# A fused decoder layer on one core: the first batch's work in another order on all engines

### What does this kernel compute?

```python
def act_quant(x):
    scale = jnp.max(jnp.abs(x)) / 448.0
    return (x / scale).astype(jnp.float8_e4m3fn), scale
# 1: attention, 16 heads of 16 channels, x is (4, 256, 256)
q, k, v = split_heads(x @ W_qkv)
q8, qs = act_quant(q); k8, ks = act_quant(k); v8, vs = act_quant(v)
attn = softmax(q8 @ k8.T * (qs * ks) / 4.0)
x = layernorm(x + (attn @ v8 * vs) @ W_out + b_out)
# 2: adjacency from ctx (4, 256, 64); the x of (1) is adj_raw
sim = (ctx @ Wq.T) . (ctx @ Wk.T) / 16          # (4, 256, 256)
mask = sim >= (76th largest of each row)
A = sigmoid(sim) * mask;  A = (A + A.T) / 2
x = layernorm(x + (1 - gamma) * x + gamma * A)  # gamma = sigmoid(gamma_raw)
# 3: 8 experts, the best two of each token, and a shared one; hidden 128 each
x = layernorm(x + sum_e w[t, e] * down_e(silu(gate_e(x)) * up_e(x)) + sgate * shared(x))
```

### What does the change do?

The start of the kernel, up to the first x2, is put in another order on all engines:

- The maximum of the last query/key product is read from PSUM ahead of ScalarE's copy; the scaling of queries and keys waits for their reciprocals alone; the first product of the values moves behind the products that spread the scale.
- The query-side scores of a batch run in another order: the two row tiles of a head pair come behind each other, `kmask` is awaited by head pair instead of by half of the heads, and the quantized queries of batches 0 and 1 by half.
- Row maxima of batch 0 start between the maxima of the values; a round of top-k and the rounders of queries 1 and values 0 move behind eight of these maxima or further. Part of the transpositions of weights and similarities 2 and 3 move in between the exponentials of batch 0.
- The rounders of batch 2's keys and queries, one pair of steps over both before, are two pairs: keys before batch 0's heads are read out, queries behind x2. Two rounds of batch 1's top-k move ahead of batch 0's first hidden product.
- Twelve constant products between the key scores of batch 1 and two behind the transposition of x2 are left out; the transposition of the router's weights moves behind the projection.

```diff
--- before.py
+++ after.py
...
         plan(("cq", 1), "SA0")
-        plan(("sim", 2), "ST0")
-        plan(("sim", 3), "ST0")
         early = [("xt", 0), ("xt", 1), ("qk", 0), ("qk", 1), ("xt", 2), ("xt", 3)]
-        early += [("qk", n) for n in range(2, 8)] + [("v", n) for n in range(4)] + [("wt", n) for n in range(NWG)]
+        early += [("qk", n) for n in range(2, 8)] + [("v", n) for n in range(4)]
+        early += [("wt", n) for n in (0, 1, 2, 3, 8, 9)] + [("sim", 2), ("sim", 3)] + [("wt", n) for n in (4, 5, 7, 6)]
         for n, key in enumerate(early):
...
-        km_done = [sem(f"kmask_half{u}_written") for u in range(2)]
+        km_done = [sem(f"kmask_pair{hp}_written") for hp in range(HG // 2)]
...
                     sp.dma_start(kmask[HD * hh:HD * (hh + 1), b % 2, hh:NH:HG, :],
-                                 k8[HD * hh:HD * (hh + 1), :, :]).then_inc(km_done[hh // 4], 16)
+                                 k8[HD * hh:HD * (hh + 1), :, :]).then_inc(km_done[hh // 2], 16)
 
...
             on_grid(1, 1)
+            pool.wait_ge(rounders_done[0], 2)
+            on_grid(0, 2)
             on_grid(1, 0)
-            on_grid(0, 2)
 
...
                 pool.tensor_tensor(x_sb[:, t, :], x_sb[:, t, :], bout[:], ALU.add).then_inc(bias_added, 1)
+            pool.wait_ge(rounders_done[1], 3)
             on_grid(1, 2)
+            on_grid(2, 1)
             def low_weights(first, last):
...
                 if b == 0:
-                    on_grid(2, 1)
                     inv_std(0, 1)
...
 
-                act.wait_ge(scales_done, 2 if kind < 2 else 3)
+                act.wait_ge(scales_done, 1 if kind < 2 else 3)
                 if b >= 1:
...
             for n in range(2, 8):
+                if n == 7:
+                    act.wait_ge(last_peak, 1)
                 qk_out(n)
...
                     tanh_sim(0)
-            values_out(0)
             similarities(1)
...
             scale_qkv(0, 0)
-            for n in range(1, 4):
-                values_out(n)
+            values_out(0)
+            context_q(1)
+            weigh_sim(0)
+            values_out(1)
             scale_qkv(1, 1)
-            context_q(1)
+            values_out(2)
+            values_out(3)
+            weights_out(0)
+            scale_qkv(1, 0)
+            weights_out(1)
+            weights_out(2)
+            scale_qkv(0, 2)
+            weights_out(3)
+            weights_out(8)
+            weights_out(9)
+            maxima_out(0, 0)
+            exponentials(0, 0, 2)
+            weights_out(4)
+            exponentials(0, 2, 3)
             similarities(2)
-            scale_qkv(1, 0)
+            exponentials(0, 3, 4)
             similarities(3)
-            weigh_sim(0)
-            for n in range(6):
-                weights_out(n)
-            scale_qkv(0, 2)
-            for n in range(6, NWG):
-                weights_out(n)
-            maxima_out(0, 0)
-            exponentials(0, 0, 6)
+            exponentials(0, 4, 5)
+            weights_out(5)
+            weights_out(7)
+            exponentials(0, 5, 6)
+            weights_out(6)
+            exponentials(0, 6, 7)
             maxima_out(0, 1)
-            exponentials(0, 6, 8)
+            exponentials(0, 7, 8)
             weights_out(NWG)
...
             exponentials(0, 12, 14)
-            weights_out(NWG + 3)
+            scale_qkv(1, 2)
+            scale_qkv(2, 1)
             exponentials(0, 14, NH)
+            maxima_out(1, 0)
             weights_out(NWG + 4)
-            gates_out()
-            scale_qkv(1, 2)
             attended(0, 1)
-            maxima_out(1, 0)
             scale_wout()
...
 
-                if second:
-                    scale_qkv(b + 2, 1)
-                    scale_qkv(b + 2, 0)
                 if b == 0:
...
                     attention_across(0)
+                    weights_out(NWG + 3)
                     exponentials(1, 2, 4)
+                    scale_qkv(2, 0)
                     maxima_out(1, 1)
+                    gates_out()
                     exponentials(1, 4, 8)
...
                 else:
+                    if second:
+                        scale_qkv(b + 2, 1)
+                        scale_qkv(b + 2, 0)
                     if nxt:
...
                 for i in range(first, last):
-                    g, t, hp = i // (2 * HG // 2), (i // (HG // 2)) % 2, i % (HG // 2)
+                    g, t, hp = i // (2 * HG // 2), i % 2, i // 2 % (HG // 2)
                     h = g * HG + 2 * hp
...
                 hf, kind, g = n // 4, (n // 2) % 2, n % 2
+                if n == 7:
+                    src = full(dve, ("qk", n))
+                    dve.tensor_reduce(amax[:, kind, 2 * hf + g:2 * hf + g + 1], src[:, :], AX.X, ALU.max,
+                                      apply_absolute_value=True).then_inc(last_peak, 1)
+                    break
                 m = abs_max(kind, 2 * hf + g, ("qk", n), qkraw[:, kind, g, hf * 512:(hf + 1) * 512])
...
             after(m)
+            dve.wait_ge(last_peak, 1)
             dve.tensor_reduce(amax3[:, 0:2], amax[:, 0:2, :], AX.X, ALU.max).then_inc(amax_done, 1)
...
             dve.tensor_scalar(gdiag[:, :], ident[0:2, 0:2], gmax[:, 0:1], None, ALU.mult).then_inc(gmax_done, 1)
-            m = abs_max(2, 0, ("v", 0), vraw[:, 0:2, :].rearrange("p t c -> p (t c)"))
             src = full(dve, ("mx", 1))
...
             quantize_first()
+            m = abs_max(2, 0, ("v", 0), vraw[:, 0:2, :].rearrange("p t c -> p (t c)"))
             m = abs_max(2, 1, ("v", 1), vraw[:, 2:4, :].rearrange("p t c -> p (t c)"))
             m = abs_max(2, 2, ("v", 2), vraw[:, 4:6, :].rearrange("p t c -> p (t c)"))
+            row_maxima(0, 0, 1)
             m = abs_max(2, 3, ("v", 3), vraw[:, 6:8, :].rearrange("p t c -> p (t c)"))
...
             dve.tensor_reduce(amax3[:, 2:3], amax[:, 2, :], AX.X, ALU.max).then_inc(amax_done, 1)
+            row_maxima(0, 1, 2)
             src = full(dve, ("mx", 2))
             release(dve.tensor_reduce(gmaxv[:, :], src[0:1, 0:P], AX.X, ALU.max), ("mx", 2))
-            rounders(1, 1)
+            row_maxima(0, 2, 3)
             src = full(dve, ("mx", 3))
...
             dve.reciprocal(inv3[:, 2:3], scale3[:, 2:3]).then_inc(scales_done, 1)
+            rounders(1, 1)
+            row_maxima(0, 3, 8)
+            split_maxima(0, 0)
+            rounders(0, 2)
+            rounders(1, 0)
+            row_maxima(0, 8, NSF)
+            split_maxima(0, 1)
             topk_rounds(0, 6, 7)
-            row_maxima(0, 0, 1)
-            rounders(1, 0)
-            row_maxima(0, 1, 9)
-            split_maxima(0, 0)
-            row_maxima(0, 9, 12)
-            rounders(0, 2)
-            row_maxima(0, 12, NSF)
-            split_maxima(0, 1)
             row_maxima(1, 0, 2)
...
             rounders(1, 2)
-            row_maxima(1, 11, 13)
+            rounders(2, 1)
+            row_maxima(1, 11, 12)
 
...
                     heads_out(0)
-                    row_maxima(1, 13, NSF)
+                    row_maxima(1, 12, NSF)
                     split_maxima(1, 1)
-                    rounders_of_queries_and_keys(2)
                     residual1(0)
...
                     norm2(0)
+                    rounders(2, 0)
                     topk_rounds(1, 0, 2)
...
                 if b == 0:
-                    topk_rounds(1, 2, cuts[2])
+                    topk_rounds(1, 2, 5)
                 if nxt and not second:
...
                     if b == 0:
-                        topk_rounds(1, (3, 4, 6, 7, 8)[f], (4, 6, 7, 8, 9)[f])
+                        topk_rounds(1, (5, 5, 6, 7, 8)[f], (5, 6, 7, 8, 9)[f])
                     elif second and f + 1 < NP2:
...
                 if first == 0:
-                    if b < 2:
-                        pe.wait_ge(quantized[0], 2 * (b + 1))
-                    else:
+                    if b >= 2:
                         pe.wait_ge(q_moved, 16 * 4 * (b - 1))
...
                 for i in range(first, last):
-                    g, t, hp = i // (2 * HG // 2), (i // (HG // 2)) % 2, i % (HG // 2)
+                    g, t, hp = i // (2 * HG // 2), i % 2, i // 2 % (HG // 2)
                     u = hp // 2
-                    if g == 0 and t == 0 and hp % 2 == 0:
-                        pe.wait_ge(km_done[u], 16 * 4 * (b + 1))
+                    if g == 0 and t == 0:
+                        pe.wait_ge(km_done[hp], 16 * 2 * (b + 1))
+                        if b < 2 and hp % 2 == 0:
+                            pe.wait_ge(quantized[0], 2 * b + u + 1)
                     h = g * HG + 2 * hp
...
 
-            values(0)
+            similarities(1)
             great_transpose(0, amax3[:, 0:2])
-            similarities(1)
             context_across(1)
...
             end_fill(pe.matmul(dst[:, 0:2], ones[0:2, :], gdiag[:, :], start=True, stop=True), ("mx", 1))
+            values(0)
+            context_q(1)
             for n in range(1, 4):
                 values(n)
```

(85 more changed lines are left out.)

### Where does the old version spend its time?

The page is one execution under the profiler, slowest core; times in us unless marked ns, Lnnn a source line. Parts: engine busy times, 40 slices in busy tenths (PEclk is TensorE's granted clock), DMA queues, the critical chain, the costliest instruction groups (busy, mean ns, idle before and its releaser), DMA issues.

```text
span 235.3 us, 4072 instructions
## 1 busy us (share of the span) xinstructions
PE 216.1 (92%) x1380; PEld 157.7 (67%) x1380; DVE 183.9 (78%) x568; ACT 119.0 (51%) x211; POOL 94.6 (40%) x99
## 2 busy tenths in 40 slices
PE   7999997879989899799899999998998999999991
PEld 2554765736555568567656777875566999889980
DVE  6299689999989869999999889988965878562123
ACT  2444465789896871118965644667734411224100
POOL 8400037649045540432441526268292245122621
PEclk9999999999999999999999999999999999999999
DMA  4799100000000016000001060000000600006001
GB/s 136 248 356 307 62 8 14 24 0 3 0 3 5 19 29 202 0 0 3 1 24 28 0 221 29 0 1 0 3 0 20 207 22 1 3 24 223 4 0 45
DMA packets 12207, 13.39 MB, mean 57 GB/s; under 512 B 2445, under 2 KB 11418, under 8 KB 11674
## 3 DMA queue, kind: packets, MB, share of 16 engines
q1 hardware_dynamic: 12186, 13.13, 18.0%
HBM read 11.18 MB, written 1.09 MB: 52 GB/s over the span
## 4 chain that ended last, share of the span: by engine, by line
PE 45%; DVE 5%; ACT 4%; issue 3%; POOLq 0%; POOL 0%; ACTq 0%; DVEq 0%
PE MU L1319 11%; PE MG L1319 9%; PE MU L1332 4%; PE MG L1332 4%; PE AV L1276 3%; PE SA L1332 3%; PE ST L1261 3%; ACT wgu_expo_silu L636 2%; PE AV L1301 2%; PE SA L1242 2%; PE AV L1158 2%; DVE negm L898 2%; PE SA L1158 1%; PE AV L1352 1%; DVE work L823 1%
## 5 line engine op out<-in xcount | busy, mean ns | idle before, releaser
L470 POOL TENSOR_TENSOR wd_hid<-hid,cb 128x512 f32<-128x512 f32 x20 | 25.7, 1301 | 46.4 <-DMA cb<-comb_dram 25.2
L636 ACT ACTIVATE wgu_expo_silu<-ST,cexp 128x512 f32<-128x512 f32 x64 | 40.3, 687 | 8.0 <-PE ST L1261 8.0
L898 DVE TENSOR_REDUCE negm<-SA 128x2 f32<-128x512 f32 x64 | 41.0, 682 | 1.6 <-PE SA L1242 1.2
L664 ACT ACTIVATE wgu_expo_silu<-MG 128x512 f32<-128x512 f32 x20 | 12.0, 598 | 45.4 <-PE MG L1319 45.4
L417 POOL TENSOR_TENSOR qs<-qs,qm 128x512 f32<-128x512 f32 x11 | 14.0, 1272 | 48.7 <-DVE qm L869 39.5
L976 DVE TENSOR_TENSOR hid<-MU,wgu_expo_silu 128x512 f32<-128x512 f32 x20 | 13.8, 690 | 17.6 <-PE MU L1319 15.3
L1261 PE MATMUL ST<-qx,kmask 128*128 128x256 bf16 x128 | 23.0, 274 | 4.7 <-ACT wgu_expo_silu L636 2.8
L818 DVE MAX8 top<-work 128x8 f32<-128x256 f32 x72 | 26.7, 413 | 0.0
L823 DVE MATCH_REPLACE8 work<-top,work 128x256 f32<-128x256 f32 x64 | 25.7, 408 | 0.0
L447 POOL TENSOR_TENSOR rstd<-vare,halfneg 128x2 f32<-128x2 f32 (+1 forms) x16 | 10.2, 639 | 37.6 <-DVE vare L923 37.5
L1242 PE MATMUL SA<-kmask,qx 128*128 128x512 bf16 x64 | 21.9, 381 | 3.4 <-DVE negm L898 3.4
(11 more groups left out here) (212 smaller groups left out, 477.2 us busy)
## 6 DMA issues: line engine op xcount, KB each, us to landing
cb<-comb_dram SPq DMA_DIRECT2D x4, 1152.0 KB, 5.7
x_sb<-in_x_dram SPq DMA_DIRECT2D x2, 512.0 KB, 4.8
wgu_expo_silu<-in_L_ffn_w_gate_dram SPq DMA_DIRECT2D x1, 1024.0 KB, 8.7
wgu_expo_silu<-in_L_ffn_w_up_dram SPq DMA_DIRECT2D x1, 1024.0 KB, 8.7
wd_hid<-in_L_ffn_w_down_dram SPq DMA_DIRECT2D x2, 512.0 KB, 6.4
out_dram<-yo SPq DMA_DIRECT2D x8, 128.0 KB, 1.7
wqkv_avT_attn<-in_L_attn_W_qkv_dram SPq DMA_DIRECT2D x1, 512.0 KB, 5.1
kmask<-k SPq DMA_DIRECT2D x32, 16.0 KB, 1.8
```

The costliest lines, as they stand in the source:

```text
L470: pool.tensor_tensor(hid[:, 2 * f:2 * f + 2, :], hid1[:, n % RING, :, :], weight, ALU.mult).then_inc(hid_done, 1)
L636: release(act.activation(expo[:, h % ER, :, :], src[:, :].rearrange("p (t s) -> p t s", t=QT), ACT.Exp, scale=cexp[:, 0:1]), ("st", b, h))
L898: release(dve.tensor_reduce(negm[:, t, h:h + 2], src[:, :].rearrange("p (h s) -> p h s", h=2), AX.X, ALU.max, negate=True), ("s", b, i))
```

### What were the times without the change?

| | before |
|---|---|
| time, median of 3 runs | 237.1 us (236.96 to 237.42) |
| profiled execution, its time | 237.15 us |
| its span | 235.3 us |
| mean granted clock of TensorE | 0.999 of full |
| TensorE matmul busy | 216.1 us, 92% |
| VectorE busy | 183.9 us, 78% |
| ScalarE busy | 119.0 us, 51% |
| GpSimd busy | 94.6 us, 40% |
| chain that ended last | followed back to 97.06 us: TensorE 45%, VectorE 5%, ScalarE 4% of the span |

### What was expected?

The prediction took VectorE to bound the kernel up to batch 0's x2; 1.9 us at x2 plus 0.4 us from top-k rounds made 2.3 us, 237.1 to 234.8 us, range 232.6 to 237.6 us.

### Did it help?

Change in run time: +1.4%.

The changed kernel takes 241.38 us (median of 6 executions, 238.70 to 243.79), the kernel before 237.16 us; the ratio is 1.0142, 95% interval 1.0090 to 1.0194. The ratios of this document compare means and leave out executions more than 1.5% above the fastest of their kernel, here the two longest (240.48 us against 237.11 us); the medians of all six give 1.018. By the ratio it is slower by about 1.4%. The spread is new: 5.1 us, where the kernel before has 0.8 us, and it goes with TensorE's mean granted clock, from 0.992 in the shortest execution to 0.966 in the longest.

The account below looks back on a forecast made before the run.

Parts of the forecast that it names:

- the way in which the time might end on the other side: Without fourteen constant products TensorE's clock halves as experts begin, 5 us of fp32 products double: 239.5 us; slower 0.16.
- it priced the rounders by their splitting, 0.3 us: VectorE up to x2: splitting the rounders costs 0.3 us, but one pair lies behind x2.
- the scales come sooner: Start: ScalarE copy off the path 0.59 us, product's turn some 0.7, second scale's wait 0.3; keys quantized about 1.4 us sooner.
- the first query scores can start sooner: Batch 0, with one half of the queries and one head pair: query scores may start some 3.5 us sooner than 38.48 us.
- the exponentials start some 4 us sooner: Maxima ahead of top-k start exponentials some 4 us sooner; ScalarE gives back about half to weights moved between them.
- the two rounds of top-k ahead of the first hidden product: They fill the 1.43 us wait there; as that product then waits about 1.5 us itself, counted as 0.4 us gained.
- leaving out the constant products costs nothing between heads and x2: Between heads and x2 constants cost little: the last ended near when the projection's operand was ready, 0.2 us.
- the heads come about 1.7 us earlier: Batch 0's attention heads: the earlier query scores, maxima and exponentials bring them about 1.7 us sooner.
- the forecast of 1.9 us at x2: End of the reordered start: batch 0's x2 comes 1.9 us earlier, the larger term of the sum.
- stretches with 3.6 of 5 us busy had kept 1.00: Argument against the slower case: TensorE's clock stayed at 1.00 in stretches with only 3.6 of 5 us busy.

### Why was the prediction wrong?

The prediction was 234.8 us, faster; measured were 241.38 us, a ratio of 1.0142 to the kernel before. The likeliest case and the range both missed; the way in which the time might end on the other side was named, at 239.5 us and a chance of 0.16.

**Main cause.** Two moves in VectorE's order put work in front of what TensorE waits for. The maximum of batch 1's scores that frees the PSUM bank for the next query scores now stands behind the reading out of the first batch's attention heads, and the rounders of batch 2's keys stand ahead of both. TensorE takes its queue in order, so the key scores and the transposed attention behind these query scores wait as well: in the changed kernel it sits idle 0.97 and 1.45 us from 69 to 72 us, and then its granted clock drops from 1.00 to 0.50. With VectorE's order around the heads put back, and the one wait of GpSimd that goes with it, the changed kernel took 237.0 us, a ratio to the kernel before of 1.0012 (0.9970 to 1.0054, four executions) instead of 1.0142; with one more edit ahead of 55 us it was 1.0063 (1.0034 to 1.0092) over 12 executions, so between half and nearly all of the loss hangs on this order. With the maximum alone put back it was 1.0066; and the kernel before with that one maximum moved behind the heads took 238.58 us, ratio 1.0063 (1.0043 to 1.0082), at full clock, with 1.38 us of waiting that is found again in a residual 1.4 us late. From the heads to the first residual it is 5.0 us in the kernel before, 6.5 us with that maximum alone moved and 6.7 us in the changed order with filling products, all at full clock, and 4.8 us with the order put back. The prediction has no term for this: it priced the rounders by their splitting, 0.3 us, and put the maximum behind the heads at nothing without a reason.

**What was right.** That the scales come sooner, by the copy taken out, the earlier product and the shorter wait: batch 0's keys are quantized 1.2 us sooner, where 1.4 us were forecast. That with one head pair and half of the queries the first query scores can start sooner: 2.9 us against 3.5 us. That the exponentials start some 4 us sooner: 4.4 us. That the two rounds of top-k ahead of the first hidden product are no loss agrees with the one trace at hand, though no run moved them alone: in an execution of the changed kernel that held its clock (with the one maximum put back), the third hidden product came 20.2 us behind the start of x2's normalization, against 20.7 us before; a gain of 0.4 us was forecast. That leaving out the constant products costs nothing between heads and x2: the stretch takes 12.16 us with and without them.

**The step that failed: "the heads come about 1.7 us earlier".** It took a lead at the start of a stretch for a lead at its end. The second half of batch 0's maxima is split at 52.5 us in both kernels. From 44 to 52 us VectorE is busy 7.69 us before and 5.98 us after: three of the remaining query scores stand in TensorE's queue behind 1.03 us of similarities or behind transpositions of weights that came earlier before, and VectorE waits 0.6 us ahead of the maximum of each. The work that the change moved out of the first half was not gone: TensorE's part stood in the second half, and a round of top-k, 1.4 us of VectorE that came ahead of the maxima before, stands behind them. With the early half of the change alone the kernel took 240.04 us, ratio 1.0110, and its second half was split at 52.4 us: the forecast of 1.9 us at x2 had no ground. In two kernels with the changed order up to the heads whose traces held the clock up to there (the changed kernel with filling products) the heads came at 67.99 and 68.05 us, 1.2 us later than the 66.82 us before instead of 1.7 us earlier. In the changed kernel's own profiled execution they came 3.1 us later, at 69.95 us; the 1.9 us more go with its fall of the clock near 55 us, and x2 was 4.8 us late.

**The second step that failed: the constant products left out of the sum as carriers of the clock.** The prediction held against the loss of clock that stretches with 3.6 of 5 us busy had kept 1.00. What came was thinner than that: the kernel before without its fourteen constant products took 239.12 us, ratio 1.0091 (1.0066 to 1.0116), with TensorE busy 2.31 of 4 us ahead of 82 us and then a clock of 0.64 over the next 4 us; the constants are worth 2 us. That is the case that the prediction named for the other side: the place is right, and its 239.5 us is near in part by luck, as it sets some 5 us lost to the clock against a gain of 2.3 us that was not there, where the missing constants cost 2 us. But it is not all of the changed kernel's loss: with as many filling products put back the changed kernel still took 240.24 us, ratio 1.0145, and with eleven more, in an execution whose clock held up to TensorE's last product, its span was 237.1 us against 235.3 us.

**How much is waiting and how much is clock.** The six executions of the changed kernel run from a span of 236.9 us at a mean clock of 0.992 to 242.0 us at 0.966. In the longest, which was profiled, the clock is at 0.50 near 55, 72 and 85 us. Its eight fp32 products at 87.44 us took 3.62 us instead of 1.89 us. Its 6.6 us are all there at the third hidden product, VectorE's product behind the experts' first matmuls (105.61 us against 98.99 us): 3.1 us arise up to the heads, 2.3 us more up to the first residual, 0.6 us come back up to x2, and 1.8 us are added behind it, where the clock is at half from 85 to 92 us. The Trainium skill describes such swings on its page "TensorE: Matmul & The Clock Gate", in the section "A second HAM failure mode: psum-queue depth-cycling": in a kernel measured there, small waits between groups of matmuls that cycle through PSUM banks made the clock swing between half and full. The trace agrees in kind: the query scores cycle through two banks, the waits were 0.97 and 1.45 us, and the level behind them was 0.50. The same page, under "Part 1: The HAM clock gate", says that the clock events of three measured kernels showed the two levels alone and none between; whole microseconds at 0.50 or 1.00 in the windows here fit that, and values such as 0.93 fit windows with both.

**What stays open.** Whether a given execution falls near 55 us is not settled: with the same order up to there and the same 0.95 or 0.96 us of TensorE's work from 52 to 54 us, the clock fell in three profiled executions and held in three others; one execution of four fell in one kernel and, going by their mean clocks, three of four in another, whose later part was that of before. So four executions are few, and the 1.0012 with the order around the heads put back may flatter it. Taking the waits from 52 to 54 us away put the lack of work 2 us later (TensorE busy 0.75 of 2 us), and only three of 12 executions then held 0.997 or more (median 237.92 us). The parts don't add up: made alone in the kernel before, the moved maximum, the constants left out and the early half cost 0.6, 0.9 and 1.1%, together more than the 1.4% of the whole change. That they share the same falls of the clock would explain it, but is argued and not shown. The changed kernel with its early half alone undone was not run, and neither were the rounders alone.

### What carries over to other kernels?

A reader of PSUM banks that a later fill needs must come ahead of work that only its own engine wants: ask of each move on one engine what stands in the other's queue behind the thing that it delays. A lead gained at the start of a stretch is real only when the last item of the stretch comes earlier as well; follow the displaced work to where it now stands. Products of constants that look free to remove may be what carries the clock to the next dense stage, and a kernel that loses it can show it as a spread between executions that goes with the mean clock, as the changed one did here (5.1 us against 0.8 us).

### What did the runs show of the hardware?

- The clock fell to 0.50 behind pieces of idle time no longer than 1.45 us with a little work between them (0.57 us of TensorE in 3 us), and stayed there for 3 to 7 us in which TensorE was nearly full (7 us from 85 to 92 us).
- The same thin stretch, 0.95 or 0.96 us of TensorE's work in the 2 us from 52 to 54 us, stood in six profiled executions of different kernels. Behind it the clock fell to 0.50 in three and stayed at 1.00 in three.
- It did not fall each time: a wait of 1.38 us between batch 1's query scores left it at 1.00 in the profiled execution, and executions of one and the same kernel ran at mean clocks from 0.979 to 0.998 (237.25 to 240.21 us).
- At half the clock the fp32 products of the experts take nearly twice as long (3.62 us against 1.89 us for eight of 128x256), while VectorE's and ScalarE's instructions beside them kept their length (a row maximum 0.69 us before and after, two exponentials 1.27 us).
